# A vision block on eight cores: C spread by DMA, a D term by VectorE, and a new order of the engines' work

## The chip, the cores and the metric

One Trainium2 chip, eight cores. Each core runs the same program on its own 16 of the 128 images and nothing is exchanged. The metric is the device time of the slowest core in microseconds (us), the median of several executions.

## The reference, cut to what matters

```
h   = patch_embedding(x) + position + bias          # 16 patches of 768 numbers and one class token an image
xn  = layernorm(h)
xin, z = split(xn @ W_in)                            # 384 channels each
xc  = silu(conv4(xin) + conv_b)                      # full 384 x 384 convolution over 4 taps
B, C = split(xc @ W_x)                               # 16 states each
dlt = softplus(xc @ W_dt + b_dt)
state = exp(dlt * A) * state + dlt * xc * B          # over 17 tokens, 384 channels x 16 states
y   = sum over states of state * C  +  D * xc        # the D term
h   = h + layernorm((y * silu(z)) @ W_out) * gamma + beta
h   = h + ffn(layernorm(h))     # two products, int8 activations and weights rounded to -1, 0, 1, with rms norms
```

## The kernel before, in words

A core has 16 images of 17 tokens. They form two groups for the front (6 and 10 images: 102 and 170 columns) and three tiles for the scan and the rest: tile 0 has 6 images (102 tokens), tiles 1 and 2 have 5 each (85). The 16 states of a tile are cut into sets of 4 (tile 0) or of 6, 5 and 5 (tiles 1 and 2), and each set into three chunks of 128 channels. One (tile, set, chunk) is a unit: 30 in all, 0 to 11 for tile 0, 12 to 20 for tile 1, 21 to 29 for tile 2. A unit passes through these steps:

- `decays` (ScalarE, L593): one Exp per state, 4 for each unit of tile 0; those of units 12 to 20 do tiles 1 and 2 together, 5 or 6 each, so there are none after unit 20.
- `w`, the inflow. For most sets of tiles 1 and 2 (`PE_MADE`) it is a matmul of the transposed u with B spread on a diagonal (`inflow`, L1007; `widen_b` on GpSimd, L484; `keep_b` and `keep_uT` on ScalarE). For the others B is spread over the partitions by TensorE (`select`, L956) and VectorE multiplies (L740).
- `scan` (VectorE, L750), into one of 9 ring buffers.
- `weigh_state` (GpSimd, L469): the states times C. For sets in `PAIRED` an addition halves them (L474).
- `state_sum` (TensorE, L977): sums the states into the PSUM bank of y by a matmul with the identity. The bank begins with `dterm` (L967), three matmuls of xc with diag(D) that ScalarE made (L527).

C gets to all partitions as B does: `split_bc` (VectorE) cuts B and C in three bf16 parts, `select` spreads a row by a bf16 matmul with a column of the identity, and `keep_c` (L568, once L707 on VectorE) copies the bank to SBUF. That is 48 such matmuls and ten copies, beside 21 matmuls for B.

After the last unit of a tile come `scan_out` (L757, times silu(z)), `out_product` (L1021), `out_moments`, `out_normal` with an inverse root on GpSimd (`root`, L435), `first_scales`, `quantise_first`, two transposes (`turn1`), the products `gate` and `up` (L1038), `gate_silu`, `ffn_gate` (L797), `weigh` (L497 or L805), `ffn_amax`, `second_scales`, `quantise_second`, `turn2`, `ffn2` and `final`. The ffn weights are made ready on the way: `weight_sums` and `wsum_total`, `weight_clip` (GpSimd, in f32, L458), `weight_round` and `weight_level` (ScalarE, L606 and L611).

What runs when is written out by hand: `PE_BEFORE`, `DVE_BEFORE`, `ACT_BEFORE` and `POOL_BEFORE` say for each unit number what an engine does ahead of it, and which of the eight PSUM banks a product takes. Each engine runs its list in order. `warm` (L853) is a number of idle matmuls of ones. All large loads go through SyncE's queue in the order of `SP_ORDER`. The first product, `emb`, comes behind 25 warm calls (each call is two instructions in the trace, as all f32 matmuls are here). Three waits matter below:

```
            def take(eng, name, i, j=0):            # a bank: until its last user is done
            pool.wait_ge(S["h_ready"], k + 1)       # weigh_state: the scan of its unit
            pe.wait_ge(S["f_ready"], 3)             # gate, up, ffn2: all three pieces of weights
```

## Time and profile before

| | us |
|---|---|
| median of 3 runs | 115.34 (115.22 to 115.5) |
| the profiled execution | 115.5 |
| its span on the slowest core | 113.7 (cores 112.7 to 113.7) |
| busy: TensorE, VectorE, ScalarE, GpSimd | 101.5, 70.8, 68.8, 62.6 |

The profiled execution takes 1.8 us more than its span. Its slices are 2.84 us each. Times below are microseconds from the start of the span. PE is TensorE, PEld its weight loads, DVE VectorE, ACT ScalarE, POOL GpSimd, SP SyncE.

### The profile page before, as it was taken

To read this page: it belongs to the slowest core of one execution; us is meant where nothing else is said; L and a number is where in the kernel's file an instruction comes from. 1 tells how busy PE (TensorE), PEld (TensorE's weight loads), DVE (VectorE), ACT (ScalarE), POOL (GpSimd) and SP (SyncE) were. 2 spreads that over 40 slices of the span, in tenths; PEclk is the share of its full clock that TensorE was granted. 3 is DMA by queue.
4 is the path that set the end of the run, shared out by engine and by line. 5 is a ranking of instruction groups with operands and counts; after the bars stand their busy time and mean duration, and the time that the engine had idled before them with its cause. 6 is when DMAs were issued, how large, how long until landed. Compare 5 with 4: busy or idle time off the path is not lost.

```text
span 113.7 us, 2041 instructions; the slowest of 8 cores (112.7 to 113.7 us)
## 1 busy us (share of the span) xinstructions
PE 101.5 (89%) x663; PEld 85.2 (75%) x663; DVE 70.8 (62%) x162; ACT 68.8 (60%) x177; POOL 62.6 (55%) x82
## 2 busy tenths in 40 slices
PE   6999979999999999999999699979999997728950
PEld 6998969998899999989874466864656876416930
DVE  0000300000777799992999979989999799684841
ACT  4022115115499999999999999999462221435550
POOL 7200100000330899999489997998999984126600
PEclk9999999999999999999999999999999999995898
DMA  2899999994000000000000000000000000000001
GB/s 74 196 279 238 302 380 327 327 331 184 6 0 0 3 0 9 0 0 0 0 3 0 0 6 0 0 0 0 0 0 6 0 0 3 0 0 3 0 28 46
DMA packets 2480, 7.82 MB, mean 69 GB/s; under 512 B 402, under 2 KB 710, under 8 KB 2342
## 3 DMA queue, kind: packets, MB, share of 16 engines
q1 hardware_dynamic: 2272, 7.62, 21.4%
q10 hardware_dynamic: 198, 0.08, 0.5%
q8 instruction: 5, 0.08, 0.3%
q14 instruction: 5, 0.04, 0.1%
HBM read 7.49 MB, written 0.21 MB: 68 GB/s over the span
## 4 chain that ended last, share of the span: by engine, by line
PE 43%; ACT 31%; DVE 15%; issue 4%; POOL 3%; DVEq 0%; ACTq 0%; POOLq 0%
ACT dec L593 21%; PE ps L853 8%; PE ps L914 7%; PE ps L869 6%; PE ps L889 4%; PE ps L926 4%; PE ps L1007 4%; PE ps L977 3%; DVE rings L750 3%; PE ps L1038 2%; ACT Cs L568 2%; POOL sm L435 2%; PE ps L865 1%; DVE st L665 1%; DVE sm L810 1%
## 5 line engine op out<-in xcount | busy, mean ns | idle before, releaser
L469 POOL TENSOR_TENSOR rings<-rings,Cs 128x408 f32<-128x408 f32 (+2 forms) x30 | 32.4, 1081 | 4.4 <-ACT Cs L568 3.1
L750 DVE TENSOR_TENSOR_SCAN rings<-dec,ps 128x408 f32<-128x408 f32 (+2 forms) x30 | 30.7, 1051 | 1.3 <-ACT dec L593 0.4
L593 ACT ACTIVATE dec<-dlt,A 128x96 f32<-128x96 f32 (+1 forms) x96 | 29.1, 401 | 0.0
L435 POOL TENSOR_TENSOR sm<-sm,mhalf 85x1 f32<-85x1 f32 (+1 forms) x12 | 7.2, 600 | 30.4 <-DVE sm L670 30.0
L977 PE MATMUL ps<-rings,ident 128*128 128x255 f32 (+3 forms) x84 | 19.2, 373 | 0.9 <-POOL rings L474 0.9
L914 PE MATMUL ps<-xinT,cw 128*128 128x96 f32 (+5 forms) x144 | 18.5, 288 | 0.1
L914 PEld LDWEIGHTS ps<-xinT,cw 128*128 128x128 f32 x144 | 18.0, 191 | 0.3 <-ACT xinT L542 0.3
L977 PEld LDWEIGHTS ps<-rings,ident 128*128 128x128 f32 x84 | 14.2, 189 | 3.7 <-POOL rings L474 1.0
L853 PE MATMUL ps<-ones 128*128 128x128 f32 x92 | 14.8, 334 | 1.1 <-POOL ones L419 1.1
L853 PEld LDWEIGHTS ps<-ones 128*128 128x128 f32 x92 | 14.6, 250 | 1.4 <-POOL ones L419 1.1
L1007 PE MATMUL ps<-cw 85*128 85x425 f32 (+1 forms) x30 | 13.0, 557 | 0.1
L667 DVE BATCH_NORM_STATS2 st<-ps 85x6 f32<-85x192 f32 (+1 forms) x3 | 1.1, 363 | 18.5 <-PE ps L869 18.5
L474 POOL TENSOR_TENSOR rings<-rings 128x204 f32<-128x204 f32 (+2 forms) x15 | 9.4, 625 | 1.2
L740 DVE TENSOR_TENSOR ps<-ps,u 128x408 f32<-128x408 f32 (+1 forms) x15 | 8.7, 577 | 1.0 <-PE ps L956 0.5
L1007 PEld LDWEIGHTS ps<-cw 85*128 85x128 f32 x30 | 5.3, 189 | 4.4 <-issue 3.7
L513 ACT ACT_TABLE_LOAD x6 | 7.7, 1283 | 0.9 <-PEq L1127 0.8
L889 PE MATMUL ps<-xnT,wi 96*128 96x102 f32 (+1 forms) x48 | 6.9, 294 | 0.5 <-ACT xnT L537 0.5
L889 PEld LDWEIGHTS ps<-xnT,wi 96*128 96x128 f32 x48 | 6.3, 190 | 0.8 <-issue 0.7
L869 PE MATMUL ps<-rings,xp 128*85 128x192 f32 (+1 forms) x36 | 6.6, 332 | 0.0
L869 PEld LDWEIGHTS ps<-rings,xp 128*85 128x85 f32 (+1 forms) x36 | 5.4, 158 | 0.9 <-issue 0.8
L554 ACT ACTIVATE xc<-ps,vec 128x102 f32<-128x102 f32 (+1 forms) x6 | 2.0, 376 | 6.4 <-PE ps L914 6.4
L956 PEld LDWEIGHTS ps<-bcS,eye 96*128 96x128 bf16 x69 | 4.0, 99 | 2.3 <-issue 1.2
(111 smaller groups left out, 134.4 us busy)
## 6 DMA issues: line engine op xcount, KB each, us to landing
cw<-conv_w SPq DMA_DIRECT2D x4, 576.0 KB, 12.0
raw<-f_in SPq DMA_DIRECT2D x1, 1024.0 KB, 19.0
wdx<-w_dtx SPq DMA_DIRECT2D x1, 720.0 KB, 15.3
rings<-tok_w SPq DMA_DIRECT2D x2, 288.0 KB, 5.3
wi<-w_in SPq DMA_DIRECT2D x1, 576.0 KB, 10.9
row<-rows SPq DMA_DIRECT2D x1, 544.0 KB, 17.1
xp<-x SPq DMA_DIRECT2D x1, 510.0 KB, 14.2
raw<-f_out SPq DMA_DIRECT2D x1, 384.0 KB, 19.3
```

Source lines behind the costliest of these rows:

```text
L435: pool.tensor_tensor(number(t, to), number(t, var), mhalf[0:M[t]], ALU.pow).then_inc(S[taken], 1)
L469: pool.tensor_tensor(h, h, flat(Cs[t][:, s0:s0 + ns, :]), ALU.mult).then_inc(S["c_weighed"], 1)
L474: pool.tensor_tensor(a, a, h[:, left * M[t]:], ALU.add).then_inc(S["pC_ready"], 1)
L593: last = act.activation(to, src, ACT.Exp, scale=A[:, c, s:s + 1])
L740: dve.tensor_tensor(chunks(w, ns), chunks(bank(b, n), ns), u[:, c:c + 1, TCOL[t]].to_broadcast([P, ns, M[t]]), ALU.mult).then_inc(S["w_rea ...
L750: dve.tensor_tensor_scan(ring[k % RING][:, 0:n], flat(dec[g][:, c, TILES_OF[g].index(t), s0:s0 + ns, :]), w, 0.0, ALU.mult, ALU.add).then_ ...
L853: pe.matmul(bank(b, P), ones[:], ones[:], start=True, stop=True)
L869: last = pe.matmul(bank(b, HID, M[t]), xp[g][:, k, at], tw[:, k, :], start=False, stop=(k == KP - 1))
L889: last = pe.matmul(bank(b, N[g], P, m * N[g]), wi[:, c, first_col + m * P:first_col + (m + 1) * P], xnT[:, c, COLS[g]], start=(c == 0), st ...
L914: last = pe.matmul(to, cw[:, tap, c, m * P:(m + 1) * P], src, start=(starts and c == 0), stop=(ends and c == IC - 1))
L977: last = pe.matmul(bank(b, nc_ * M[t], P, cs[0] * M[t]), ident[:], h[:, :, r * M[t]:(r + 1) * M[t]], start=False, stop=(end and r == left ...
L1007: pe.matmul(bank(b, ns * M[t]), uT[t][0:M[t], c * P:(c + 1) * P], wide_b[t][0:M[t], s0:s0 + ns, :], start=True, stop=True).then_inc(ready_ ...
```

## The change

1. C no longer passes through TensorE and ScalarE, except for set 0 of tile 0 (`C_SELECTED`). `split_bc` signals when C lies in SBUF (rows 16 to 31 of `bc_left`); SyncE writes it to DRAM scratch, waits, and reads it back with the same row for all 128 partitions. For tiles 1 and 2 the split in bf16 parts is gone, since all their inflows are now made by TensorE.
2. `dterm` is one matmul of zeros that opens the bank; VectorE then writes D * xc into it (`d_term`). ScalarE makes no diag(D).
3. x0 and the patch weights come in two joined loads. raw1 (ffn weights) is loaded ahead of x1, rows last.
4. The weights are clipped after rounding, in bf16 on VectorE (`weight_clip`), and not on GpSimd ahead of it. The inverse of the scales is a reciprocal on VectorE.
5. `PE_MADE` gains set 2 of tile 1; `PAIRED` loses set 1 of tile 1.
6. The eps of each variance is added by GpSimd in `root`, not by VectorE; the scales' arithmetic is rearranged, and the mean of squares loses a step.
7. All five orders are new, the warm matmuls too.

```diff
-PAIRED = {(0, 0), (0, 1), (0, 3), (1, 1), (2, 0)}
-PE_MADE = {(1, 0), (1, 1), (2, 0), (2, 1), (2, 2)}
+PAIRED = {(0, 1), (0, 3), (2, 0), (0, 0)}
+PE_MADE = {(1, 2), (2, 1), (2, 2), (1, 0), (1, 1), (2, 0)}
+C_SELECTED = {(0, 0)}
+DVE_WEIGHED = set()
-SP_ORDER = ['x0', 'tok0', 'tok1', 'tap1', 'wi', 'tap2', 'tap0', 'tap3', 'x1', 'dtx', 'rows', 'raw1', 'wo', 'raw2']
+SP_ORDER = ['in0', 'in1', 'wi', 'tap1', 'tap2', 'tap0', 'tap3', 'raw1', 'x1', 'dtx', 'raw2', 'wo', 'rows']
 PE_BEFORE = {
+    0: [("warm", 9, 0, 5), ("warm", 13, 0, 4), ("emb", 0, 0, 3), ("warm", 11, 0, 2), ("turnx", 0, 0, 7),
+        ("xin", 0, 0, 0), ("z", 0, 0, 3), ("conv", 0, 0, 4), ("conv", 0, 1, 4), ("conv", 0, 2, 4),
...
+        ("conv", 0, 8, 6), ("conv", 0, 9, 6), ("conv", 0, 10, 6), ("conv", 0, 11, 6), ("emb", 1, 0, 7),
+        ("dt", 0, 0, 1), ("emb", 2, 0, 0), ("dt", 0, 1, 2), ("dterm", 0, 0, 7), ("dt", 0, 2, 6),
+        ("turnx", 1, 0, 0), ("turnx", 2, 0, 5), ("bc", 0, 0, 1), ("xin", 1, 0, 4), ("w", 0, 0, 2),
+        ("selB", 0, 0, 1), ("selB", 0, 1, 5), ("selC", 0, 0, 6), ("selB", 0, 2, 3)],
...
+    6: [("w", 6, 0, 4), ("conv", 1, 11, 0), ("z", 1, 0, 6), ("dt", 1, 0, 0), ("selB", 0, 3, 6), ("sum", 0, 0, 7)],
+    7: [("w", 7, 0, 1), ("bT", 1, 0, 5)],
+    8: [("w", 8, 0, 4), ("bc", 1, 0, 1)],
...
+    23: [("w", 23, 0, 2), ("sum", 6, 0, 7)],
...
+    26: [("w", 26, 0, 2), ("out", 1, 0, 1), ("turn1", 0, 0, 5), ("dterm", 2, 0, 7)],
...
+    len(UNITS): [("gate", 0, 0, 4), ("sum", 7, 0, 7), ("up", 0, 0, 1), ("sum", 8, 0, 7), ("sum", 9, 0, 7),
+        ("sum", 10, 0, 7), ("out", 2, 0, 2), ("turn1", 1, 0, 6), ("gate", 1, 0, 5), ("up", 1, 0, 1),
+        ("warm", 11, 0, 7), ("turn1", 2, 0, 3), ("gate", 2, 0, 4), ("up", 2, 0, 5), ("warm", 5, 0, 7),
+        ("turn2", 0, 0, 2), ("warm", 11, 0, 7), ("turn2", 1, 0, 2), ("ffn2", 0, 0, 4), ("turn2", 2, 0, 7),
+        ("ffn2", 1, 0, 6), ("ffn2", 2, 0, 3)],
 DVE_BEFORE = {
...
+    9: [("d_term", 0), ("clamp_delta", 1, 0)],
+    10: [("split_bc", 1), ("make_delta", 1, 0)],
+    12: [("weight_scales", 0)],
+    15: [("scan_out", 0)],
+    16: [("d_term", 1)],
+    17: [("out_moments", 0)],
+    19: [("out_normal", 0)],
+    21: [("weight_clip", 0)],
+    24: [("weight_clip", 1), ("first_scales", 0), ("scan_out", 1)],
+    27: [("out_moments", 1), ("d_term", 2), ("weight_clip", 2)],
+    len(UNITS): [("ffn_gate", 0), ("out_normal", 1), ("weigh", 0), ("scan_out", 2), ("first_scales", 1),
+        ("out_moments", 2), ("out_normal", 2), ("first_scales", 2), ("ffn_gate", 1), ("ffn_amax", 0),
+        ("second_scales", 0), ("ffn_gate", 2), ("ffn_amax", 1), ("second_scales", 1), ("ffn_amax", 2),
+        ("second_scales", 2), ("final", 0), ("final", 1), ("final", 2)],
 ACT_BEFORE = {
+    0: [("keep_embedding", 0), ("normal_T", 0), ("x_inner", 0), ("weight_sums", 0), ("conv_silu", 0, 0),
+        ("conv_silu", 0, 1), ("conv_silu", 0, 2), ("weight_sums", 1), ("z_silu", 0), ("softplus", 0, 0),
+        ("keep_embedding", 1)],
...
+    3: [("keep_c", 0, 0)],
+    10: [("conv_silu", 1, 0), ("z_silu", 1)],
+    11: [("softplus", 1, 0), ("keep_b", 1), ("weight_sums", 2)],
+    13: [("keep_uT", 1)],
+    19: [("keep_b", 2), ("weight_round", 0)],
+    len(UNITS): [("keep_uT", 2), ("weight_level", 0), ("weight_round", 1), ("weight_round", 2), ("weight_level", 1),
+        ("quantise_first", 0), ("keep_first", 0), ("weight_level", 2), ("gate_silu", 0), ("quantise_first", 1),
...
 POOL_BEFORE = {
+    0: [("root_x", 0), ("root_x", 1), ("root_x", 2)],
+    5: [("add_beta", 0)],
+    7: [("add_beta", 1)],
+    8: [("add_beta", 2)],
+    9: [("widen_b", 1)],
...
+    25: [("root_a", 1)],
...
+            for g in range(NG):
+                q.wait_ge(S["c_kept"], g + 1)
+                for t in TILES_OF[g]:
+                    q.dma_start(c_rows[t], bc_left[STATE:2 * STATE, TCOL[t]]).then_inc(S[f"c{t}_written"], 16)
+                for t in TILES_OF[g]:
+                    q.wait_ge(S[f"c{t}_written"], 16)
+                    s0 = min(SG[t][i][0] for i in range(len(SG[t])) if (t, i) not in C_SELECTED)
+                    row_of_c = c_rows[t][s0:].rearrange("s n -> (s n)").rearrange("(o n) -> o n", o=1)
+                    q.dma_start(flat(Cs[t][:, s0:]), row_of_c.to_broadcast([P, (STATE - s0) * M[t]])).then_inc(
+                        S[f"c{t}_loaded"], 16)
...
+                own.then(pool.tensor_scalar(number(t, var), number(t, var), eps, None, ALU.add))
...
+            def weight_clip(n):
+
+                f = pieces[n][1]
+                dve.wait_ge(S["f_levelled"], n + 1)
+                dve.tensor_scalar(f, f, 1.0, -1.0, ALU.min, ALU.max).then_inc(S["f_ready"], 1)
...
+            def d_term(t):
+
+                b = PLAN["y", t, 0][0]
+                dve.wait_ge(S["y_zeroed"], t + 1)
+                for p in range(len(PARTS[OF[t]])):
+                    freed(dve, "conv", OF[t], p)
+                d = vec[:, V_D:V_D + IC].rearrange("p (c o) -> p c o", o=1).to_broadcast([P, IC, M[t]])
+                dve.tensor_tensor(chunks(bank(b, IC * M[t]), IC), xc[:, :, TCOL[t]], d, ALU.mult).then_inc(
+                    S[f"d{t}_added"], 1)
...
             def dterm(t, _, b):
...
-                for c in range(IC):
-                    pe.matmul(bank(b, M[t], P, c * M[t]), diag[:, c, :], xc[:, c, TCOL[t]], start=(c == 0), stop=False)
+                pe.matmul(bank(b, IC * M[t]), nothing[:], some[:, 0:IC * M[t]], start=True, stop=False).then_inc(
+                    S["y_zeroed"], 1)
```

## Rows read from the trace of the kernel before

**Rows 1.** The page's first two parts: busy time and share; transfer rates by slice.
```profile
PE 101.5 (89%) x663; PEld 85.2 (75%) x663; DVE 70.8 (62%) x162; ACT 68.8 (60%) x177; POOL 62.6 (55%) x82
...
GB/s 74 196 279 238 302 380 327 327 331 184 6 0 0 3 0 9 0 0 0 0 3 0 0 6 0 0 0 0 0 0 6 0 0 3 0 0 3 0 28 46
```

**Rows 2.** Windows: stretch, length, busy PE, PEld, DVE, ACT, POOL, granted clock, DMA.
```profile
66.20:76.50 10.30, 9.52 (x70) 7.58 (x70) 9.35 (x18) 10.18 (x31) 9.37 (x12) 1.00 0.01 2
76.50:88.10 11.60, 11.51 (x45) 6.98 (x44) 11.38 (x18) 7.18 (x11) 10.80 (x12) 1.00 0.01 1
88.10:95.40 7.30, 7.00 (x41) 5.93 (x38) 6.13 (x20) 1.45 (x3) 5.86 (x8) 1.00 0.00 1
...
103.00:104.00 1.00, 1.00 (x4) 0.44 (x3) 0.60 (x2) 0.41 (x3) 1.00 (x2) 0.50 0.03 8
```

**Rows 3.** The chain that ended last, in order of time: start, length, what.
```profile
1.10 8.74 PE ps L853 x50
...
38.13 9.58 ACT dec L593 x36
...
95.38 0.43 DVE u L757
```

**Rows 4.** TensorE's timeline: start, length, instruction, count.
```profile
17.46 8.24 PE L914 MATMUL ps<-xinT,cw 128*128 128x102 f32 x72
...
33.37 1.52 PE L889 MATMUL ps<-xnT,wi 96*128 96x102 f32 x12
...
35.53 1.97 PE L889 MATMUL ps<-xnT,wi 96*128 96x170 f32 x12
...
60.36 2.80 PE L1007 MATMUL ps<-cw 85*128 85x510 f32 x6
...
88.59 6.51 PE L977 MATMUL ps<-rings,ident 128*128 128x255 f32 x36
...
102.72 1.87 PE L1038 MATMUL ps<-f,q 96*85 96x512 bf16 x4 [0.49 <-ACT q L620]
```

**Rows 5.** VectorE's timeline, with the idle time before and its releaser.
```profile
35.26 0.59 DVE L740 TENSOR_TENSOR ps<-ps,u 128x408 f32<-128x408 f32 x1 [0.46 <-PE ps L956]
...
53.35 1.00 DVE L685 TENSOR_SCALAR xinT<-ps,vec 128x170 f32<-128x170 f32 x3 [2.15 <-PE ps L926]
...
76.86 5.29 DVE L750 TENSOR_TENSOR_SCAN rings<-dec,ps 128x425 f32<-128x425 f32 x5
...
86.10 1.96 DVE L750 TENSOR_TENSOR_SCAN rings<-dec,ps 128x425 f32<-128x425 f32 x2
```

**Rows 6.** ScalarE's timeline around the end of the decays.
```profile
71.03 1.06 ACT L611 ACTIVATE f<-raw 128x1024 bf16<-128x1024 f32 x1
...
73.96 0.99 ACT L568 ACTIVATE Cs<-ps 128x425 f32<-128x425 f32 x2
74.84 1.71 ACT L593 ACTIVATE dec<-dlt,A 128x160 f32<-128x160 f32 x5
```

**Rows 7.** GpSimd's timeline: the last weighing of a unit (29).
```profile
92.55 1.08 POOL L469 TENSOR_TENSOR rings<-rings,Cs 128x425 f32<-128x425 f32 x1
```

**Rows 8.** Groups by line and shape: busy us, mean ns of one, idle before.
```profile
L740 DVE TENSOR_TENSOR ps<-ps,u 128x425 f32<-128x425 f32 x3 | 1.8, 592 | 0.4 <-ACT Cs L568 0.4
...
L716 DVE CAST bc_second<-bc_left 96x170 bf16<-96x170 f32 x1 | 0.2, 248 | 0.0
...
L716 DVE CAST bc_second<-bc_left 96x102 bf16<-96x102 f32 x1 | 0.2, 210 | 0.0
...
L451 POOL TENSOR_TENSOR wsn<-ws,mone 128x2 f32<-128x2 f32 x1 | 0.2, 195 | 0.0
```

**Rows 9.** DMA issues: what, count, KB each, median us to landing.
```profile
row<-rows SPq DMA_DIRECT2D x1, 544.0 KB, 17.1
...
xp<-x SPq DMA_DIRECT2D x1, 306.0 KB, 3.5
```

**Rows 10.** SyncE's waits: us in total, times, longest.
```profile
SPq L276 <- DMA out<-res: 1.7, 1, 1.7
```

More of the change, by code:

```diff
@@ L165 @@
-    25: [("first_scales", 0)],
-    28: [("scan_out", 1)],
-    len(UNITS): [("ffn_gate", 0), ("second_mean", 0), ("weigh", 0), ("out_moments", 1), ("ffn_amax", 0),
-        ("second_scales", 0), ("out_normal", 1), ("scan_out", 2), ("first_scales", 1), ("out_moments", 2),
-        ("out_normal", 2), ("first_scales", 2), ("ffn_gate", 1), ("second_mean", 1), ("ffn_amax", 1),
-        ("ffn_gate", 2), ("second_scales", 1), ("second_mean", 2), ("ffn_amax", 2), ("second_scales", 2),
-        ("final", 0), ("final", 1), ("final", 2)],
+        ("make_delta", 0, 0), ("first_moments", 2), ("clamp_delta", 0, 1), ("normalise", 1), ("normalise", 2),
@@ L271, in then, with vit_block @@
         self.eng.wait_ge(self.sem, self.n)
[L274 removed]
+def vit_block(nc, first, x1, kinds, onehot, vecs, w_in, conv_w, w_dtx, w_out, f_in, f_out, rows, out):
     ctx = ExitStack()
@@ L866, in emb @@
                 for k in range(KP):
-                    if k == KP // 2:
-                        pe.wait_ge(S["tok1_loaded"], 16)
-                    last = pe.matmul(bank(b, HID, M[t]), xp[g][:, k, at], tw[:, k, :], start=False,
+                    if k == half:
+                        pe.wait_ge(S["in1_loaded"], 16)
+                    part, x_at, w_at = head[:, k // half], k % half * N[0], half * N[0] + k % half * HID
+                    x = xp1[:, k, at] if g == 1 else part[:, x_at:x_at + N[0]]
+                    last = pe.matmul(bank(b, HID, M[t]), x, part[:, w_at:w_at + HID], start=False,
                                      stop=(k == KP - 1))
```

332 lines of the change are left out of this document (161 added, 171 removed), and 7 rows, old and new, of the table PE_BEFORE.

## The prediction

> **What bounds the kernel now.** I read the page's first part [rows 1], then the chain of waits [rows 3], then windows by stage [rows 2], then the timelines of the engines through the places where the chain changes engine [rows 4 to 7]. The reader should see in the first that TensorE is busy for 101.5 of 113.7 us, which looks like the bound. The chain says something else. TensorE sets the pace only in the front, and a part of that is the 50 idle matmuls of the start (8.74 us). From 38.13 on it is ScalarE: 36 decays back to back, and after them most of its list. The window from 66.20 to 76.50 has ScalarE busy for 10.18 of 10.30 us, and the last decays end at 74.84 + 1.71 = 76.5 [rows 2, 3, 6]. Then VectorE takes over (11.38 of 11.60 us), scans its last unit at 86.10 + 1.96 = 88.1, and then TensorE: 36 sum instructions in 6.51 us from 88.59 to 95.1, without a gap [rows 2, 4, 5]. GpSimd finishes unit 29 at 92.55 + 1.08 = 93.6 [rows 7], when those sums still have to run. `scan_out` of tile 2 starts at 95.38 [rows 3]. Call that moment S. From S to the end it is one dependent chain of 18.3 us. So the change is worth what it takes off the front, off ScalarE up to 76.5, off VectorE up to S, and off the chain behind S.
>
> **The front.** 22 warm calls in place of 25 are 6 instructions fewer, at 8.74 / 50 = 0.17 us each on average, and less for the late ones: -0.7 us. The joined loads bring the same 882 KB. x0 landed 3.5 us after issue [rows 9], and nothing in the chain waits for loads, so joining them is worth nothing by itself. The 11 warm calls behind `emb` take about 0.5 us more than the gap they fill. `z` of group 0 (1.52 us, net 1.35) now stands between `xin` and `conv`, in part over the 0.5 us that ScalarE's copy takes anyway. The convolution, 17.46 before, starts about 0.6 us later and ends at 26.35 for 25.7 [rows 4]. The add of eps costs GpSimd 0.2 us by its nearest row (L451, 195 ns), and the step that it replaces on VectorE is of the same size, so each root is about even.
>
> From the end of the convolution to the first product on VectorE (35.26) it was 9.5 us [rows 5]. Now `z` is out (-1.35), `xin` of group 1 is in (+1.97), `dterm` is one matmul (+0.15), and TensorE waits some 0.4 us for the second normalised tile: 10.7 us, so the first product comes at about 37.2, 2 us later. This is not carried on. The old order stopped VectorE between units 0 and 2 for a copy of C, and walking the new lists in order with the trace's durations, I have unit 2 scanned at 41.9 for 41.7. Meanwhile three weight sums have left ScalarE's crowded stretch at 31 to 36 (two of them into its idle time during the convolution, raw1 being loaded ahead of x1), so decays stay ahead.
>
> **The middle, up to the last decays.** The convolution of group 1 starts when `xin` and its copy are done, with no `select` in the way: 0.6 us earlier. VectorE stood still for 2.15 us before 53.35 [rows 5], waiting for `dt` of group 1. I have `dt` done 0.8 us earlier, behind `z_silu` in the same table. From there ScalarE loses five copies of C (about 0.45 each), one `weight_level` (1.06) and `keep_uT(2)` (0.4), and gains a weight sum (1.0) and a `weight_round` (1.15): -3.6 + 2.15 = -1.45 [rows 6]. With the 0.8 that is -2.2: last decays at 74.3 for 76.5. VectorE loses three inflow products (592 ns each) and one second of splitting, and gains two D terms of 0.45 and a reciprocal, so it stays behind ScalarE's pace, not ahead [rows 8]. Unit 20 is scanned by 75.4 for about 77.8 [rows 5].
>
> **C through DRAM.** `split_bc(1)` leaves C in SBUF at about 55.6. The stores: two issues, then 1.7 us, the final wait for a store [rows 10]. The load is 696 KB for a tile; 306 KB took 3.5 us at the head of the queue [rows 9], and 390 KB more at the 300 GB/s of the busy slices add 1.3: 4.8 [rows 1]. C of tile 1 is there at 63.4. GpSimd wants it at 62.2. What is queued behind the wait is all of its work for tiles 1 and 2; my walk has 2.6 us of waits for scans in it, and 1 us more before the sums need unit 29, so all of that is absorbed up to 65.9. On tile 0 C lands at 42.7 and unit 3 wants it at 44.2. SyncE's queue holds nothing else by then but the stores of the output. So: nothing. The bound from above is the 17.1 us of `rows` [rows 9], which was a transfer behind a full queue; from below 3.5. The Trainium skill (DMA: Bandwidth & Descriptors, Anatomy of one DMA) puts a fixed 2.0 us on each transfer, mostly for the receipt. The sum by it would be 55.6 + two times 2.0 + 1.6, or 61.2, and nothing changes.
>
> **VectorE and TensorE up to S.** From 75.4 VectorE does: a wait for the first levelled weights (0.45, they are behind `keep_uT(2)` now: 74.3 + 0.48 + 1.06 = 75.85), clip, units 21 to 23 (3.35), clip, scales (0.9), `scan_out` (0.4), three units (0.97 each by the last two [rows 5]), `out_moments` (1.1), D term (0.45), clip. The clips have no row. One of 1024 bf16 elements lies between 0.2 us (a small one-source op) and 1.2 (one cycle an element; GpSimd's clip took as much). The nearest rows are the casts from SBUF, 210 and 248 ns for 102 and 170 elements: 0.56 ns an element, 0.75 us for 1024. Theirs is f32 in, and the clip has 16 bits on both sides, so I take 0.55, and 0.45 for the short piece. The Trainium skill (VectorE: DVE Perf Modes, Mode 4×_2P) says that such an operation yields four elements a cycle, 0.42 us as an estimate; the casts show about two a cycle at most and can't confirm four. By it S would come out the same, for the reason in the next paragraph.
>
> The third clip then ends at 75.4 + 11.1 = 86.5. The last product before `gate(0)` on TensorE is w of unit 29. From `keep_uT(2)` at 74.9 TensorE has nine w (0.9 each, [rows 4]), sums of unit 20's set, `out(1)`, `turn1(0)`: until 86.8. `gate(0)` waits for all three clips and stands ahead of the sums: from 86.8, gate 0.45, `up` 0.45, 36 sum instructions 6.5 = 94.2. GpSimd ends unit 29 at about 92.1 and is not last. VectorE, after unit 29 at 89.7, has `ffn_gate`, `out_normal` and `weigh` until 93.5. S = 94.3 for 95.38: -1.1 us.
>
> **Behind S.** `gate` and `up` of tile 2 ran partly at a granted clock of 0.50, the lower level (1.2 GHz): 1.87 us for four, after TensorE had idled for 2 us [rows 2, 4]. Now 11 warm calls stand ahead of `turn1(2)`; if the clock holds, it is 1.1 us: -0.75. Against it, tile 0's second half (`ffn_amax`, scales) is now in VectorE's way there, so that `ffn_gate(2)` gains only 0.5 and `second_scales(2)` 0.3; the quantising factor now comes after three operations instead of four, which is in this. Net -0.3.
>
> **The sum.** 115.5 - 1.1 - 0.3 = 114.1 for the profiled execution; the median stands 0.16 below it, so **114.0 us**. The middle is covered by VectorE's work: if ScalarE gained nothing there, S would still be set by the clips.
>
> **Rivals.** (A) Slower: the late first product is carried through. Its place is VectorE's unit 0 at 37.2 in place of 35.3; the price is the 2 us that I took as made good. For it: VectorE and GpSimd are both some 90% busy from 38 on, so they have little to catch up with. Against it: in the old trace ScalarE, not VectorE, has no gap there, and its decays now come sooner. It decides when more than 1.3 of the 2 us stays; with all of it the time is 114.0 + 2.0 = 116.0. (B) Slower still: C of tile 1 lands late. From 65.9 on each microsecond goes through, and the time is above the old one from 67.5 on. At the 17.1 us of `rows` it lands at 75.7, and the end is near 123. Against it: the queue is empty by then. (C) No change: the clips hold `gate(0)`, and the sums stand behind it. This begins at a clip of 0.65 us. At 1.2 the third ends 1.8 later, 88.3, S = 95.8, and 115.5 + 0.4 - 0.3 - 0.16 = 115.4. For it: there is only 0.3 between 86.5 and 86.8. (D) More: relieved of 44 `select` matmuls, their waits for banks and ten copies, the engines run tighter than my walk; were ScalarE and VectorE never to wait for each other, the idle time of VectorE between 66 and 76 (0.95 us, [rows 2]) and a third more off the clips would come off too: 112.6.
>
> **Chances.** The forecast's own case (113.2 to 115.0) 0.50; D 0.17; C 0.12; A 0.15; B 0.06. What a measurement of this kernel can tell from no change is about 0.2%, 0.23 us. Faster is the first two, 0.67; same is C, 0.12; slower is A and B, 0.21. Range 112.3 to 115.9: it reaches to D and to nearly all of C and half of A, and leaves out B.
>
> **What would show it.** `emb` starts at about 9.2; the first product on VectorE near 37; the last decays near 74.3; the three clips at 0.3 to 0.75 us; no wait of GpSimd for a load above 2 us; `gate(0)` at 86.5 to 87.5, with TensorE gapless behind it; S near 94.3; a granted clock of 1.0 over the last `gate` and `up`. It is wrong if GpSimd waits for C until 66 or later, if the decays end at 76, or if S lies beyond 95.4.

## The result, and the profile after

| | before | after |
|---|---|---|
| median, us | 115.34 | 114.98 (7 runs, 114.85 to 118.27) |
| ratio after / before | | 0.9963 [0.9952, 0.9974] |
| the profiled execution | 115.5 | 114.86 |
| its span on the slowest core | 113.7 | 112.9 (cores 110.9 to 112.9) |

Forecast were 114.0 us and a gain of 1.34. The kernel is faster by 0.36 on this chip, a quarter of what was forecast. The ratio leaves out executions in which single cores ran at a lower clock and came in late; 118.22 and 118.27 are two of them.

The page of its slowest core, core 4, has the busy times, and in its fourth part the shares of the chain by engine and by line:

```profile
PE 101.6 (90%) x637; PEld 84.6 (75%) x637; DVE 70.3 (62%) x150; ACT 64.8 (57%) x166; POOL 60.3 (53%) x85
...
PE 52%; POOL 18%; DVE 12%; DMA 8%; issue 5%; ACT 3%; POOLq 0%; DVEq 0%
PE ps L982 16%; POOL rings L479 11%; PE ps L918 9%; DMA Cs<-c_rows 6%; PE ps L957 6%; PE ps L937 6%; PE ps L1049 6%; POOL sm L455 3%; PE ps L994 3%; DVE rings L781 2%; DMA c_rows<-bc_left 2%; POOL sm L454 2%; POOL rings L484 2%; PE ps L1005 1%; DVE res L835 1%
```

Busy times hardly moved against [rows 1]. The chain did: before, ScalarE's decays led it from 38.13 on [rows 3], with 31% of it for ScalarE and 3% for GpSimd; now ScalarE has 3% of it, GpSimd 18% and DMA 8%. The chain itself, in order of time, from the middle to `scan_out(2)` (L817):

```profile
54.47 2.27 DMA c_rows<-bc_left
56.75 6.91 DMA Cs<-c_rows
...
79.75 0.38 POOL sm L454
80.22 0.57 POOL sm L455
...
94.65 0.44 DVE u L817
```

Two things stand in it that were not there before: C's read from DRAM (6.91 us), and the new addition of eps (L454) ahead of each inverse root (L455).

Windows that answer to [rows 2], and one over the last `gate` and `up` (the clock is the third number from the end):

```profile
66.20:76.50 10.30, 8.54 (x32) 5.50 (x31) 8.29 (x15) 10.13 (x25) 9.05 (x11) 1.00 0.01 2
76.50:88.10 11.60, 10.75 (x42) 6.78 (x41) 10.66 (x20) 4.19 (x6) 10.64 (x13) 1.00 0.00 0
...
102.00:103.00 1.00, 0.66 (x4) 0.41 (x5) 0.93 (x3) 0.92 (x4) 1.00 (x1) 1.00 0.00 0
```

VectorE has 2.0 us of gaps in the first window, where it had 0.95. TensorE's timeline shows the convolution, a wait for GpSimd, `gate(0)`, the last sums, and `gate` and `up` of tile 2:

```profile
17.41 8.19 PE L982 MATMUL ps<-xinT,cw 128*128 128x102 f32 x72
...
68.11 2.82 PE L1049 MATMUL ps<-rings,ident 128*128 128x255 f32 x12 [1.14 <-POOLq L486]
...
86.72 0.61 PE L1110 MATMUL ps<-f,q 96*102 96x512 bf16 x2 [0.85 <-DVE f L755]
...
89.36 5.26 PE L1049 MATMUL ps<-rings,ident 128*128 128x255 f32 x30 [0.30 <-POOLq L486]
...
102.34 1.03 PE L1110 MATMUL ps<-f,q 96*85 96x512 bf16 x4 [0.49 <-ACT q L637]
```

VectorE's timeline: the first product (L771), the wait for `dt`, `out_normal(0)` (L835), and the three clips (L755):

```profile
36.56 0.59 DVE L771 TENSOR_TENSOR ps<-ps,u 128x408 f32<-128x408 f32 x1 [0.24 <-PE ps L1025]
...
51.46 1.00 DVE L702 TENSOR_SCALAR xinT<-ps,vec 128x170 f32<-128x170 f32 x3 [0.71 <-PE ps L994]
...
71.09 1.08 DVE L835 SCALAR_TENSOR_TENSOR res<-o,sm,res 102x192 f32<-102x192 f32 x1 [1.48 <-POOL sm L455]
...
75.72 0.61 DVE L755 TENSOR_SCALAR f<-f 128x1024 bf16<-128x1024 bf16 x1
...
79.65 0.40 DVE L755 TENSOR_SCALAR f<-f 128x1024 bf16<-128x1024 bf16 x1
...
86.09 0.35 DVE L755 TENSOR_SCALAR f<-f 128x768 bf16<-128x768 bf16 x1
```

ScalarE's last decays, which ended at 76.5 before [rows 6] and now end at 73.06:

```profile
69.77 3.29 ACT L599 ACTIVATE dec<-dlt,A 128x160 f32<-128x160 f32 x10
```

GpSimd's timeline: its wait for C of tile 1, the root of tile 1 (an add and a power), and the last weighing, unit 29, which was at 92.55 in [rows 7]:

```profile
63.79 1.27 POOL L479 TENSOR_TENSOR rings<-rings,Cs 128x510 f32<-128x510 f32 x1 [2.51 <-DMA Cs<-c_rows]
...
85.84 0.68 POOL L454 TENSOR_SCALAR sm<-sm 85x1 f32<-85x1 f32 x1
86.59 0.56 POOL L455 TENSOR_TENSOR sm<-sm,mhalf 85x1 f32<-85x1 f32 x1
...
91.80 1.10 POOL L479 TENSOR_TENSOR rings<-rings,Cs 128x425 f32<-128x425 f32 x1 [0.15 <-POOL rings L479]
```

And the page's DMA issues of C for tiles 1 and 2, which have no counterpart in [rows 9]. The 7.8 is the median of two: 6.91 for tile 1 and 8.70 for tile 2, issued 0.38 apart.

```profile
Cs<-c_rows SPq DMA_DIRECT2D x2, 680.0 KB, 7.8
```

**All cores, one number each.** The cores start `emb` at different times, because the pace of the idle matmuls doubles at a different moment on each: from 0.21 us an instruction to 0.11, after 13 to 27 instructions on cores 0, 3 and 4. So I compare S less the start of `emb`, and the end of `final` less S. S is again the start of `scan_out(2)`.

| | S - emb | final - S | wait of GpSimd for C |
|---|---|---|---|
| before, all cores | 85.51 to 85.62 | 15.92 to 16.23 | |
| after, cores 5, 6 | 85.23, 85.07 | 15.82, 15.81 | 0.1, none |
| after, cores 0, 2, 7, 3 | 85.16, 85.10, 85.22, 85.30 | 15.81 to 15.82 | 0.5, 1.4, 1.9, 2.0 |
| after, cores 1, 4 | 85.84, 85.82 | 15.81 | 2.5, 2.5 |

Forecast for S - emb was 94.3 - 9.2 = 85.1. Six cores keep it. The two on which GpSimd waited 2.5 us for C miss it by 0.7, and one of them is the slowest core of the program; the next one, core 3, is 0.4 shorter. That is the first part of what was missing. The second, the price of eps, can't be seen by comparing cores, since none is without it; the experiments show it.

### The profile page after: what moved, and what is told of

It is laid out like the page before. It is cut to its first block, busy times and chain, and to the rows that moved or that the text cites. A ratio compares the mean times of both kernels' runs of the same rounds, so it can differ in the third digit from the quotient of the medians.

```text
span 112.9 us, 1992 instructions; the slowest of 8 cores (110.9 to 112.9 us)
## 1 busy us (share of the span) xinstructions
PE 101.6 (90%) x637; PEld 84.6 (75%) x637; DVE 70.3 (62%) x150; ACT 64.8 (57%) x166; POOL 60.3 (53%) x85
## 4 chain that ended last, share of the span: by engine, by line
PE 52%; POOL 18%; DVE 12%; DMA 8%; issue 5%; ACT 3%; POOLq 0%; DVEq 0%
PE ps L982 16%; POOL rings L479 11%; PE ps L918 9%; DMA Cs<-c_rows 6%; PE ps L957 6%; PE ps L937 6%; PE ps L1049 6%; POOL sm L455 3%; PE ps L994 3%; DVE rings L781 2%; DMA c_rows<-bc_left 2%; POOL sm L454 2%; POOL rings L484 2%; PE ps L1005 1%; DVE res L835 1%
## 5 line engine op out<-in xcount | busy, mean ns | idle before, releaser
L1049 PE MATMUL ps<-rings,ident 128*128 128x255 f32 (+3 forms) x88 | 20.2, 373 | 1.6 <-POOLq L486 1.4
L454 POOL TENSOR_SCALAR sm<-sm 85x1 f32<-85x1 f32 (+1 forms) x12 | 3.7, 311 | 31.5 <-DVE sm L687 30.9
L918 PE MATMUL ps<-ones 128*128 128x128 f32 x120 | 17.0, 307 | 1.1 <-POOL ones L438 1.1
L918 PEld LDWEIGHTS ps<-ones 128*128 128x128 f32 x120 | 16.6, 222 | 1.3 <-POOL ones L438 1.1
L1079 PE MATMUL ps<-cw 85*128 85x425 f32 (+1 forms) x36 | 15.1, 545 | 0.6 <-POOL cw L494 0.6
L683 DVE BATCH_NORM_STATS2 st<-ps 85x6 f32<-85x192 f32 (+1 forms) x3 | 1.1, 363 | 15.9 <-PE ps L937 15.9
L1079 PEld LDWEIGHTS ps<-cw 85*128 85x128 f32 x36 | 6.5, 189 | 5.4 <-issue 4.0
L633 ACT ACTIVATE xn<-xn,sm 85x192 f32<-85x192 f32 (+1 forms) x3 | 1.4, 455 | 14.3 <-DVE sm L846 14.3
L484 POOL TENSOR_TENSOR rings<-rings 128x204 f32<-128x204 f32 (+1 forms) x12 | 7.7, 643 | 0.9
L455 POOL TENSOR_TENSOR sm<-sm,mhalf 85x1 f32<-85x1 f32 (+1 forms) x12 | 6.8, 566 | 1.0
L675 DVE CAST eye<-vec 96x32 bf16<-96x32 f32 x1 | 0.2, 177 | 11.2 <-DMA vec<-vecs 11.2
L771 DVE TENSOR_TENSOR ps<-ps,u 128x408 f32<-128x408 f32 x12 | 6.8, 570 | 0.2 <-PE ps L1025 0.2
L616 ACT ACTIVATE f<-raw 128x1024 bf16<-128x1024 f32 (+1 forms) x3 | 2.9, 982 | 5.8 <-DMA raw<-f_in 5.7
```

The source lines that it names most:

```text
L455: pool.tensor_tensor(number(t, to), number(t, var), mhalf[0:M[t]], ALU.pow).then_inc(S[taken], 1)
L484: pool.tensor_tensor(a, a, h[:, left * M[t]:], ALU.add).then_inc(S["pC_ready"], 1)
L771: dve.tensor_tensor(chunks(w, ns), chunks(bank(b, n), ns), u[:, c:c + 1, TCOL[t]].to_broadcast([P, ns, M[t]]), ALU.mult).then_inc(S["w_rea ...
L918: pe.matmul(bank(b, P), ones[:], ones[:], start=True, stop=True)
L1049: last = pe.matmul(bank(b, nc_ * M[t], P, cs[0] * M[t]), ident[:], h[:, :, r * M[t]:(r + 1) * M[t]], start=False, stop=(end and r == left ...
L1079: pe.matmul(bank(b, ns * M[t]), uT[t][0:M[t], c * P:(c + 1) * P], wide_b[t][0:M[t], s0:s0 + ns, :], start=True, stop=True).then_inc(ready_ ...
```

## The experiments

Twelve kernels, four on each of three further chips (A, B, C). A ratio is to the kernel before on the same chip; absolute times of different chips are not compared. On all three the granted clock of TensorE fell to 0.81 in a stretch that began at 43 to 49, for 5 to 8 us on some cores and for 15 on others (last section). The cores that had the long one are about a microsecond late. Where I compare single cores I take such as had it alike.

| | ratio | 95% interval |
|---|---|---|
| A: C of tiles 1 and 2 from elsewhere, early | 0.9930 | 0.9902 to 0.9959 |
| A: C of tile 2 read after C of tile 1 | 0.9932 | 0.9908 to 0.9956 |
| A: `out_normal(0)` ahead of unit 21 | 1.0083 | 1.0051 to 1.0116 |
| A: before, with 22 idle calls | 0.9953 | 0.9916 to 0.9990 |
| B: after, unchanged | 1.0000 | 0.9968 to 1.0033 |
| B: eps added by VectorE | 0.9904 | 0.9880 to 0.9927 |
| B: third clip earlier | 1.0028 | 1.0003 to 1.0052 |
| B: four edits together | 0.9997 | 0.9961 to 1.0033 |
| C: before, unchanged | 1.0002 | 0.9948 to 1.0057 |
| C: before, with eps added by GpSimd | 1.0132 | 1.0066 to 1.0198 |
| C: eps by VectorE and C of tile 2 later | 0.9832 | 0.9723 to 0.9941 |
| C: the same with 18 idle calls | 1.0029 | 0.9947 to 1.0110 |

### Is it C's way through DRAM?

C of tiles 1 and 2 is read from other data while the first loads run, so that it can't be late:

```diff
+            for t in TILES_OF[1]:
+                other = conv_w[0].rearrange("p n -> (p n)")[0:STATE * M[t]].rearrange("(o n) -> o n", o=1)
+                q.dma_start(flat(Cs[t][:]), other.to_broadcast([P, STATE * M[t]])).then_inc(S[f"c{t}_loaded"], 16)
...
+                    if g == 1:
+                        continue
```

> Leaves out the real C of tiles 1 and 2: their buffers are filled from conv_w at the end of the first loads (same size, same 128-fold read), the two small stores stay, and no read follows them. Theory 1 (C through DRAM lands late, and what waits behind it on GpSimd reaches VectorE through the inverse root of tile 0): the slowest core gains what separates cores 1 and 4 (104.0 us from the first embedding matmul to the end) from the six others (103.35), so the time is 0.5 to 0.7 us below the changed kernel, ratio to the kernel before about 0.991. GpSimd's wait of 2.5 us for the load is gone, and VectorE's wait of 1.48 us ahead of out_normal(0) too. Rival (the late C is absorbed, and the spread of the slowest core comes from the start alone): ratio stays at 0.996.

The real C, but the second read is issued only when the first has landed:

```diff
                     q.wait_ge(S[f"c{t}_written"], 16)
+                    if t == 2:
+                        q.wait_ge(S["c1_loaded"], 16)
```

> SyncE issues the read of C for tile 2 only when that of tile 1 has landed. Theory 1, with the two 680 KB reads sharing the engines: tile 1 lands after about 4 to 5 us in place of 4.1 to 6.9, GpSimd waits 0 to 1 us in place of up to 2.5, and the time falls by 0.3 to 0.6 us (ratio 0.991 to 0.994). Rival (the read is slow by itself, since eight cores read at once): landing stays near 6.9 on the slow cores, and the time stays at 0.996.

In both, GpSimd waits for C on no core, and the two ratios are the same (0.9930 and 0.9932) within their 0.3%. So the way through DRAM costs nothing that these runs can see once tile 2 doesn't share the queue with tile 1. The DMA issues of the second kernel on core 4, against 7.8 above:

```profile
Cs<-c_rows SPq DMA_DIRECT2D x2, 680.0 KB, 4.4
```

The read of tile 1 took 4.8 of it on core 4 and 4.0 to 4.8 on the eight cores. In the profile after, with that of tile 2 behind it, it took 4.1 to 6.9. How much either kernel gains over the changed one isn't measured, since that one didn't run on chip A. The price is in the table by cores: nothing up to 2.0 us of waiting, 0.5 to 0.75 at 2.5.

### Does it pass through `out_normal(0)`?

On core 4 the lateness of C shows next in the 1.14 us of TensorE at 68.11 and the 1.48 us of VectorE at 71.09, where `out_normal(0)` waits for GpSimd's root. I moved it behind units 19 and 20:

```diff
-    19: [("out_normal", 0)],
-    21: [("weight_clip", 0)],
+    21: [("out_normal", 0), ("weight_clip", 0)],
```

> out_normal(0) moves in VectorE's list from ahead of unit 19 to ahead of unit 21. C is as late as before. Theory 1: the inverse root of tile 0 is then asked for later than GpSimd delivers it, VectorE's wait of 1.48 us goes, and units 19 and 20 are scanned 3 us earlier; the time falls by 0.2 to 0.6 us (0.991 to 0.9945). Rival (GpSimd itself is the bound from C's landing to the last sums, and VectorE's wait costs nothing): 0.996, with the last weighing of unit 29 at the same time.

It got slower, by 0.83%, which neither theory had. VectorE's timeline at that place (core 5, the slowest) has unit 19 with its wait:

```profile
73.05 1.04 DVE L780 TENSOR_TENSOR_SCAN rings<-dec,ps 128x425 f32<-128x425 f32 x1 [1.75 <-PE ps L1078]
```

TensorE makes w of unit 19 behind a batch of 12 sums, so VectorE has a gap of 1.75 us ahead of it, whatever stands in its list. `out_normal(0)` (about 2 us) had been filling that gap. Moved, it comes on top. The wait that I saw was thus not all lost time. On five cores of this kernel the granted clock also stood at 0.50 for 3.4 us from 83 or 84 on; core 5, the slowest, is not one of them, so that is not what made it slower.

### Do idle matmuls pay by themselves?

```diff
-    0: [("warm", 25, 0, 3), ("emb", 0, 0, 2), ("warm", 8, 0, 1), ("turnx", 0, 0, 3), ("xin", 0, 0, 7),
+    0: [("warm", 22, 0, 3), ("emb", 0, 0, 2), ("warm", 8, 0, 1), ("turnx", 0, 0, 3), ("xin", 0, 0, 7),
```

> The kernel before with 22 warm calls at the start in place of 25, nothing else. Theory (the start is set by the number of warm matmuls alone, and all behind it shifts with it): the first embedding matmul starts 0.66 to 0.7 us earlier on each core, and the time falls by 0.6 to 0.7 us, ratio about 0.994, more than the whole change brings. Rival (the loads, or a start at which TensorE reaches its pace later, take it back): 0.997 to 1.0.

0.9953 for three calls fewer, in the kernel before: one item, and a gain as large as that of the whole change, though its interval goes down to 0.1%. How far a ratio carries from chip to chip, the unchanged kernel after shows on chip B.

> The changed kernel itself, as a control beside the next three. The first measurement gave a ratio of 0.9963. On a core where GpSimd does not wait for C it should need 85.1 to 85.3 us from the first embedding matmul to scan_out(2), and 85.8 where it waits 2.5 us, if the granted clock stays at 1.0.

It was 1.0000 [0.9968, 1.0033], for 0.9963 [0.9952, 0.9974] on its first chip. The intervals barely overlap. Its final - S was 15.82 again on every core; S - emb was 85.35 on core 0, which had the short stretch of lower clock, and 85.8 to 87.1 on the others. C is not the reason: GpSimd waits 1.1 us for it at most. Two other things stand in this trace that the first chip's doesn't have. One is the clock (last section). The other is in the front of cores 1, 5 and 7, the latest ones (S - emb 86.4, 87.1 and 86.9): their convolution starts 8.9 to 9.25 us after `emb`, for 8.6 on the other five. Core 5, TensorE and VectorE:

```profile
13.41 0.35 PE L946 MATMUL ps<-ident,xn 102*96 102x102 f32 x2 [0.50 <-DVE xn L696]
```

```profile
11.21 0.18 DVE L675 CAST eye<-vec 96x32 bf16<-96x32 f32 x1 [11.21 <-DMA vec<-vecs]
```

VectorE's list begins with a step that needs `vec`, and the first normalised tile stands behind it. In the three profiles with the old loads `vec` landed at 6.4 to 9.9, and the convolution always started 7.7 after `emb`. Here it lands at 9.8 to 12.1, and the wait is there on the three cores on which that is 3.1 us or more behind the start of `emb`. I put it down to the new loads, the joined ones first; no run parts these from the rest of the order.

### Is it eps?

VectorE adds eps again right behind the variance; GpSimd adds it only for the mean of squares, three of the twelve roots:

```diff
-                own.then(pool.tensor_scalar(number(t, var), number(t, var), eps, None, ALU.add))
+                if given == "sumsq_ready":
+                    own.then(pool.tensor_scalar(number(t, var), number(t, var), eps, None, ALU.add))
...
-                return dve.bn_aggr(sm[t][0:M[t], mean:mean + 2], stats)
+                own.then(dve.bn_aggr(sm[t][0:M[t], mean:mean + 2], stats))
+                return dve.tensor_scalar(number(t, mean + 1), number(t, mean + 1), eps, None, ALU.add)
```

> The changed kernel with the eps of the nine variances added by VectorE again, right behind the aggregate, as in the kernel before; GpSimd keeps only that of the mean of squares. Theory 2 (what the rows behind S lost is the add on GpSimd, 0.22 to 0.45 us with a wait of its own, in place of 0.15 on VectorE): the two roots of tile 2 come 0.15 and 0.25 us earlier, scan_out(2) to the last result is 15.4 to 15.5 us in place of 15.81, and GpSimd has 0.7 us less to do ahead of S: 0.4 to 0.7 us in all, ratio 0.003 to 0.006 below the control. Rival (the add is hidden by the reduction that VectorE does meanwhile): within 0.1 us of the control.

The edit also moves VectorE's own wait for the aggregate from behind it to ahead of the add, so what is measured is the add with its waits. The adds for the three means of squares stay on GpSimd, and no run prices them.

0.9904 beside the 1.0000 of the changed kernel: 1.1 us, give or take 0.5. final - S falls from 15.82 to 15.41 on all eight cores, and S - emb on core 0 from 85.35 to 84.69; on the other cores that had the clock alike and no wait in the front it falls by 0.6 to 1.35. The part behind S can be followed step by step. VectorE's and GpSimd's timelines of the changed kernel (core 4), from the variance of the last tile's output to its `out_normal`:

```profile
96.83 0.18 DVE L687 BATCH_NORM_AGGREGATE sm<-st 85x2 f32<-85x6 f32 x1
...
98.00 0.41 DVE L835 SCALAR_TENSOR_TENSOR res<-o,sm,res 85x192 f32<-85x192 f32 x1 [0.54 <-POOL sm L455]
```

```profile
97.10 0.22 POOL L454 TENSOR_SCALAR sm<-sm 85x1 f32<-85x1 f32 x1 [2.94 <-DVE sm L687]
97.40 0.56 POOL L455 TENSOR_TENSOR sm<-sm,mhalf 85x1 f32<-85x1 f32 x1
99.11 0.44 POOL L454 TENSOR_SCALAR sm<-sm 85x1 f32<-85x1 f32 x1 [1.14 <-DVE sm L687]
```

And VectorE's in the kernel with eps on VectorE (core 0):

```profile
95.12 0.18 DVE L688 BATCH_NORM_AGGREGATE sm<-st 85x2 f32<-85x6 f32 x1
95.34 0.15 DVE L689 TENSOR_SCALAR sm<-sm 85x1 f32<-85x1 f32 x1
...
96.15 0.42 DVE L836 SCALAR_TENSOR_TENSOR res<-o,sm,res 85x192 f32<-85x192 f32 x1 [0.34 <-POOL sm L456]
```

From the start of the aggregate to `out_normal` it is 1.17 against 1.03 us, 0.14 more. The next root, where GpSimd's add took 0.44, costs 0.26 more in the same way (1.46 for 1.20 from the aggregate to the scales). Together that is 0.40 of the 0.41 by which final - S differs. The add of VectorE lasts 0.15. That of GpSimd lasts 0.22 where nothing is in its way, and the power behind it starts 0.3 after it; VectorE waits for all of it. The longer adds (0.38 to 0.68) are not the add's own time: each ends 0.05 to 0.08 after an instruction of VectorE that ran beside it, and with eps on VectorE the power takes that wait in its place (0.66 to 1.06 for 0.56).

The counter-test is the same edit the other way round: the kernel before, with this one item of the change.

```diff
-                own.then(dve.bn_aggr(sm[t][0:M[t], mean:mean + 2], stats))
-                return dve.tensor_scalar(number(t, mean + 2), number(t, mean + 1), scale, eps, ALU.mult, ALU.add)
+                return dve.bn_aggr(sm[t][0:M[t], mean:mean + 2], stats)
...
+                if given != "ms2_ready":
+                    own.then(pool.tensor_scalar(number(t, var), number(t, var - 1), scale, eps, ALU.mult, ALU.add))
```

> The kernel before, unchanged, profiled and timed once more beside the others. The ratio should be 1.000 within 0.003. Of interest are S less the start of emb (85.5 to 85.6 in its first profile), S to the end of the final result (15.92 to 16.23), and whether the granted clock falls in the middle here: if it does, falling in the middle is no property of the changed kernel, and its cost has to be counted on both sides.

> The kernel before with one thing of the change alone: eps (and the factor of the third variance) is put in by GpSimd ahead of the inverse root, for all roots but the last. If the addition itself is what costs (theory), the stretch behind S gets 0.3 to 0.4 longer than in the kernel before, and the whole 0.3 to 1.1 us slower, ratio 1.003 to 1.010. If it costs only where the new order put GpSimd last (rival), the ratio is 1.000 and the stretch behind S stays at 15.9 to 16.2.

It is slower by 1.3%, 1.5 us, give or take 1.0: more than any theory had. S - emb goes from 85.51 to 85.62 (the six cores that kept their clock in the middle) to 86.63 to 86.73 (likewise six), and final - S from 16.15 to 16.46 on half of the cores. (On three others it is 15.9, where the clock behind S stood at its lower level for 3.4 us only and not for 6.8.) On core 7 the first scan is 0.35 later after `emb`, and most of the rest is lost just ahead of S. GpSimd's timeline there, then that of TensorE's last sums, which had been one row without a gap, as in [rows 4]:

```profile
92.31 0.19 POOL L436 TENSOR_SCALAR sm<-sm 85x1 f32<-85x1 f32 x1 [0.15 <-POOL rings L471]
92.58 0.54 POOL L437 TENSOR_TENSOR sm<-sm,mhalf 85x1 f32<-85x1 f32 x1
93.10 1.08 POOL L471 TENSOR_TENSOR rings<-rings,Cs 128x425 f32<-128x425 f32 x1
```

```profile
92.28 1.71 PE L980 MATMUL ps<-rings,ident 128*128 128x170 f32 x10 [0.25 <-POOLq L478]
94.31 1.35 PE L980 MATMUL ps<-rings,ident 128*128 128x85 f32 x10 [0.31 <-POOLq L478]
```

GpSimd weighs the last units between roots, and each addition pushes them back until TensorE stands.

### Do the clips hold `gate(0)`?

The third level and the third clip come earlier, so that `gate(0)` has its weights long before:

```diff
-    24: [("weight_clip", 1), ("first_scales", 0), ("scan_out", 1)],
-    27: [("out_moments", 1), ("d_term", 2), ("weight_clip", 2)],
+    24: [("weight_clip", 1), ("weight_clip", 2), ("first_scales", 0), ("scan_out", 1)],
+    27: [("out_moments", 1), ("d_term", 2)],
```

> The third clip moves ahead of units 24 to 26, and the third levelling ahead of quantise_first(0), where ScalarE is idle. gate(0) can then start at about 85.9 in place of 86.7. If the clips held the sums (rival C of the prediction), scan_out(2) comes 0.6 to 0.8 us earlier. Theory 1 (the sums of tile 2 follow GpSimd's weighing of units 26 and 28, which ends at 89.1 and 91.6): TensorE waits at the second sum for unit 26 as before, and the time stays within 0.2 us of the control.

TensorE's timeline (core 0): `gate(0)` waits for no clip any more, and the sums wait for GpSimd instead.

```profile
85.13 0.60 PE L1110 MATMUL ps<-f,q 96*102 96x512 bf16 x2
...
88.51 5.25 PE L1049 MATMUL ps<-rings,ident 128*128 128x255 f32 x30 [0.87 <-POOLq L486]
```

S - emb on that core is 85.31, for 85.35 in the changed kernel on the same chip. That `gate(0)` no longer waits for the clip brings nothing: S waits for GpSimd's weighing of the last units there.

### The repairs together

The first try had four edits: eps on VectorE, the clip early, C of tile 2 later, and unit 26 weighed by VectorE.

```diff
-DVE_WEIGHED = set()
+DVE_WEIGHED = {26}
...
-    27: [("out_moments", 1), ("d_term", 2), ("weight_clip", 2)],
+    27: [("weigh_state", 26), ("out_moments", 1), ("d_term", 2)],
```

> All together: the read of C for tile 2 issued behind that of tile 1, eps by VectorE, the early third clip, and unit 26 weighed by VectorE. Theory 1 and 2: GpSimd ends unit 29 about 1.8 us earlier, the sums run without a gap from 86, scan_out(2) comes 1.0 to 1.5 us earlier and the part behind it is 0.4 shorter: 1.4 to 1.9 us below the control on the slowest core, ratio 0.980 to 0.985. Rival (VectorE, 0.6 us fuller, is then last): 0.987 to 0.99.

It lost what eps alone had gained. VectorE's timeline (core 0) shows the second and the third clip in one row of 2.25 us. The third takes 1.93 of it, from 79.06 to 80.99, and 1.93 or 1.94 on all eight cores. It doesn't wait for ScalarE, whose last level ends at 78.35. It ends 0.2 after the weighing that GpSimd does meanwhile (last section). The weighing of unit 26 adds 0.60 on VectorE, and GpSimd's timeline shows what the two cost: the root of tile 1 waits 2.03 us for VectorE. No run parts the two.

```profile
76.57 1.78 ACT L631 ACTIVATE f<-raw 128x1024 bf16<-128x1024 f32 x2
...
78.74 2.25 DVE L759 TENSOR_SCALAR f<-f 128x1024 bf16<-128x1024 bf16 x2
```

```profile
79.52 1.25 POOL L482 TENSOR_TENSOR rings<-rings,Cs 128x510 f32<-128x510 f32 x1
...
86.52 0.98 POOL L458 TENSOR_TENSOR sm<-sm,mhalf 85x1 f32<-85x1 f32 x1 [2.03 <-DVE sm L691]
```

So the second try has two of the repairs alone, eps and the later read, in the diffs above.

> The changed kernel with both repairs: eps added by VectorE, and the read of C of tile 2 held back until that of tile 1 has landed. Theory: the two costs are separate, so the slowest cores, which waited for C, lose 0.5 more than with eps alone: S less emb 84.5 to 84.9 on every core, ratio to the kernel before 0.985 to 0.989. Rival: eps alone already gave the slack for C back, then the ratio is that of eps alone, 0.990.

> The last one with 18 idle matmul calls ahead of emb in place of 22. If the front is still set by the idle calls, emb starts 0.5 to 0.9 us earlier and the whole is as much faster, ratio 0.980 to 0.985. If the loads of the tokens or the patch weights set it, emb starts where it did and the time stays. If the slower pace of the first instructions then lasts into emb, up to 0.5 of it comes back in emb and its followers.

With both repairs the ratio is 0.9832 [0.9723, 0.9941]: ahead of the kernel before by 0.6% to 2.8%. The changed kernel itself didn't run on chip C. GpSimd waits for C on no core. S - emb is 84.45 to 84.93 on the four cores with the short stretch, as forecast for every core, and 85.07 to 86.33 on the four with the long one. Whether it beats eps alone (0.9904) stays open: the intervals overlap, and eps alone had 84.50 to 84.85 with the short stretch. What speaks for a gain is one core of eps alone, core 6, which waited 1.8 us for C: 86.12, where the three others with the long stretch have 85.33 to 85.47.

With 18 idle calls in place of 22 seven cores have spans of 109.7 to 111.2, for 110.6 to 112.0 with 22. Core 3 has 115.6, and as a whole the kernel is no faster than the one before (1.0029). Its TensorE timeline ahead of the convolution, and the same two rows on core 4:

```profile
13.54 0.35 PE L948 MATMUL ps<-ident,xn 102*96 102x102 f32 x2 [0.77 <-DVE xn L700]
14.41 3.78 PE L959 MATMUL ps<-xnT,wi 96*128 96x102 f32 x24 [0.52 <-ACT xnT L546]
17.98 10.61 PE L984 MATMUL ps<-xinT,cw 128*128 128x102 f32 x72
```

```profile
12.81 0.35 PE L948 MATMUL ps<-ident,xn 102*96 102x102 f32 x2 [0.16 <-DVE xn L700]
...
16.41 8.19 PE L984 MATMUL ps<-xinT,cw 128*128 128x102 f32 x72
```

A window of core 3 shows why 3.78 and 10.61 stand where core 4 has 2.89 and 8.19:

```profile
16.00:20.00 4.00, 4.00 (x22) 4.00 (x22) 0.00 (x0) 0.42 (x1) 0.00 (x0) 0.53 1.02 338
```

TensorE had idled for 0.77 and 0.52 us, and the granted clock then stood at 0.53 from 16 to 20 (0.50, the lower of its two levels, 1.2 GHz, from 16.2 on), and at 0.70 on average over the next five. On core 4 TensorE idled for 0.16 and 0.52 and kept 1.00. Yet this idle time alone doesn't bring the fall: core 1 of the kernel with 22 calls idled for 0.76 and 0.52 at the same place, and its clock stayed at 1.00 there.

```profile
13.83 0.35 PE L948 MATMUL ps<-ident,xn 102*96 102x102 f32 x2 [0.76 <-DVE xn L700]
```

Each of the twelve executions with 18 calls has one to four cores beyond 113 us, at a mean clock of 0.93 to 0.98. The first normalised tile was late on core 3 because `vec` landed at 11.48 there, and at 10.75 on core 4. In the profile after it landed at 11.2 on core 4, `emb` came later, and the transposes waited for nothing. So the new loads have a price after all, a `vec` that comes at 9.8 to 11.4 for 7.2 to 8.7 on the first chip. The idle matmuls hid it there, and on chip B on five cores of eight.

## Why the prediction was off

The direction was right on the first chip, the size was not: a quarter of the gain came, and on chip B none. The 114.98 lies inside the range, at the very edge of the forecast's own case. Taken apart on the profiled execution (114.1 forecast, 114.86 measured), S was 94.65 for 94.3, +0.35; from S to the end of the span 18.25 for 18.0, +0.25; outside the span 1.96 for 1.8, +0.16. The median then stood 0.12 above the profiled execution and not 0.16 below it. The +0.35 is 0.7 of C's lateness on core 4, less 0.37 by which `emb` came earlier than forecast. The +0.25 is 0.41 of eps, less 0.25 of gains sized too low, and 0.08 of rounding and of what follows `final`.

- **"So each root is about even": the step that failed.** I priced the add at 0.2 us by a row of 195 ns [rows 8] and set it off against a VectorE step of the same size. The row was the wrong kind: it says what GpSimd is busy for and not when its next instruction starts. An add of 0.22 holds GpSimd for 0.3. Measured it is 1.1 us for nine roots in the changed kernel (0.41 behind S, 0.66 ahead of it on core 0 of chip B) and 1.5 us in the kernel before. I had looked at each root by itself and not at what stands behind it on GpSimd, the weighing of units 27 to 29.
- **"So: nothing" for C through DRAM** missed on two cores of eight. C of tile 1 landed at 63.66 on core 4, and I had said 63.4. That agreement is chance: C left earlier than in my walk (54.47 for 55.6), and the read took 6.91 for 4.8, because I had counted one read and two of 680 KB were in the queue. By itself it took 4.8 on this core on chip A, and 4.0 to 4.8 on all. GpSimd wanted it at 61.3 and not 62.2. The slack that I gave it, 3.7 us beyond 62.2, was about 2.0 beyond 61.3: my walk added up waits that GpSimd no longer had. Price: 0.7 us, but only where the wait was 2.5, and the sign "no wait above 2 us" failed there. Rival B was thus the right mechanism with a later threshold than the real one. The Trainium skill (DMA: Bandwidth & Descriptors, Anatomy of one DMA — SWDGE (gpsimd) path) has 2.0 us fixed for each transfer that GpSimd issues, which leads to an estimate of 3.6 for the read. These reads are SyncE's, and they took longer: 4.0 to 4.8 by themselves, up to 6.91 beside the other one.
- **The front.** `emb` starts at 8.83 (forecast 9.2; 9.77 before), and the convolution at 17.41 for 17.46, with no loss where I had 0.6: `xin` and `z` took 2.89 us in one row. The first product is at 36.56 (37.2). Rival A is refuted by the timeline: unit 2 ends at 41.24, 32.4 after `emb`, and by the same measure I had 32.7. It was 32.1 before, so 0.4 of the 2 us stays, and A began at 1.3. "Joining them is worth nothing by itself", said of the loads, held on the first chip; on chip B `vec` came late and cost three cores 0.3 to 0.7 in the front.
- **The middle.** VectorE's wait for `dt` went from 2.15 to 0.71. The last decays end at 73.06, 1.2 earlier than forecast. It is not seen at S: VectorE and GpSimd were the later ones by then, and VectorE waited 1.48 us at 71.09. VectorE's gaps between 66 and 76 grew from 0.95 to 2.0 us, so rival D, with engines that run tighter, did not come either. That ScalarE's gain would be covered by others was in the prediction, with VectorE as the cover; it was GpSimd.
- **The clips** took 0.61, 0.40 and 0.35 us (0.55, 0.55 and 0.45). The third ended at 86.44 (86.5) and `gate(0)` started at 86.72 (86.8). Rival C is refuted: with the clip out of the way `gate(0)` came earlier and S did not. The Trainium skill (VectorE: DVE Perf Modes, Mode 4×_2P) has four elements a cycle for such an operation, which gave the estimate of 0.42 us, and the 0.40 agrees. The first clip, with the same shape, took 0.61 on core 4 and 1.23 on core 6. By where it ends it was not slower by itself but waited for GpSimd (last section), a price that my sum did not have and that this place in the list could carry.
- **"GpSimd ends unit 29 at about 92.1 and is not last"** was wrong. It ended at 92.9 with TensorE waiting 0.30 for it at 89.36. Two adds of 0.38 and 0.68 stand ahead of it on GpSimd.
- **Behind S** I had -0.3. The clock did hold: `gate` and `up` of tile 2 took 1.03 us at 1.00 for 1.87 [rows 4]. But final - S fell by 0.15 only, from 15.97 to 15.81, since 0.41 of eps went against it. Without eps it is -0.55, so the gain itself was undersized by 0.25.

That six cores kept the forecast of 85.1 for S - emb is thus no proof of its terms. Without eps it is 84.5 to 84.85 on four cores, and that with the short stretch of lower clock. The price of eps that I left out and gains that I set too low cancelled, which is luck. Some sums of the prediction are off by a little and change nothing: 9.77 less 0.7 is 9.07 and not 9.2, what ScalarE loses adds up to 3.7 and not 3.6, and rival B passes the old time at 67.2 (not 67.5) and ends at 123.8.

What stays open: how much of 0.36 us is due to which remaining part. Three idle calls fewer gave 0.9953 [0.9916, 0.9990] in the kernel before. That is as much as the whole change on its first chip. It is possible that all the rest (no `select`, no copies of C, the D term, the late clips) is worth only what eps and C's lateness took away again; no run took these parts out one by one. Open too is why chip B gave 1.0000: the late `vec` and the stretch of lower clock are each large enough, and no run parts them.
